# A reordered preamble with beta on GpSimd, and eight filling products between Q and N1A

**Profile.** How to read it: one execution, slowest core, us unless ns; L and a number is a source line. 1 busy time by engine, 2 the same in 40 slices (tenths; PEclk the granted TensorE clock), 3 DMA queues, 4 the chain that set the end, 5 groups by cost and what they waited for, 6 DMA issues and landing times. The chain is left out here.

```text
span 361.8 us, 7660 instructions
## 1 busy us (share of the span) xinstructions
PE 341.0 (94%) x1608; PEld 275.5 (76%) x1608; DVE 254.9 (70%) x509; ACT 228.3 (63%) x631; POOL 176.8 (49%) x277
## 2 busy tenths in 40 slices
PE   6799669599999999999999999999999999999994
PEld 6756235488888888888888888888888888888882
DVE  2659776787777777777777777777777777777643
ACT  1023554577777777777777777777777777776640
POOL 1203243555555556555555565555555555555420
PEclk9899959899999999999999999999999999999999
DMA  7997924678888978988798888888888888886532
GB/s 200 392 355 187 355 85 130 164 207 251 245 247 247 253 241 234 257 252 240 228 263 253 242 235 255 238 251 235 256 238 252 233 260 234 256 241 197 172 121 88
DMA packets 55603, 84.00 MB, mean 232 GB/s; under 512 B 23953, under 2 KB 24338, under 8 KB 54946
## 3 DMA queue, kind: packets, MB, share of 16 engines
q1 hardware_dynamic: 48512, 64.51, 60.1%
q0 software_dynamic: 5296, 18.91, 17.4%
q10 hardware_dynamic: 1778, 0.40, 0.5%
HBM read 62.03 MB, written 21.76 MB: 232 GB/s over the span
## 5 line engine op out<-in xcount | busy, mean ns | idle before, releaser
L421 PE MATMUL bank<-n,x_hl 128*128 128x512 f32 x768 | 189.5, 395 | 0.0
L421 PEld LDWEIGHTS bank<-n,x_hl 128*128 128x128 f32 x768 | 140.3, 189 | 28.8
L885 POOL TENSOR_TENSOR zs<-zw 128x128 f32<-128x128 f32 x64 | 46.3, 724 | 111.2 <-DVE zw L716 111.1
L726 DVE SCALAR_TENSOR_TENSOR out_sb<-s_sb,beta_cols,bank 128x512 f32<-128x512 f32 x64 | 47.8, 747 | 65.8 <-issue 48.0
L861 POOL DMA_INDIRECT r_sb<-r_table,r_at x64 | 65.4, 1023 | 10.1 <-issue 3.7
L385 PE MATMUL bank<-g_hl,l_hl 128*128 128x512 f32 x192 | 54.5, 392 | 1.6 <-DVE g_hl L582 1.6
L472 ACT CAST w_b<-w_table 128x64 fp32r x128 | 25.4, 243 | 48.4 <-issue 48.3
L582 DVE TENSOR_TENSOR x_hl<-x_f,x_hl 128x512 fp32r<-128x512 f32 x64 | 49.6, 775 | 4.6 <-ACT x_hl L489 3.0
L502 ACT CAST g_hl<-bank 128x512 fp32r<-128x512 f32 x64 | 37.3, 582 | 16.0 <-PE bank L426 15.9
L466 ACT CAST u_sb<-u_table 128x256 fp32r x128 | 45.5, 402 | 0.5 <-issue 0.3
L582 DVE TENSOR_TENSOR g_hl<-bank,g_hl 128x512 fp32r<-128x512 f32 x64 | 43.8, 684 | 0.9 <-ACT g_hl L502 0.9
(11 more groups left out here) (104 smaller groups left out, 309.1 us busy)
## 6 DMA issues: line engine op xcount, KB each, us to landing
x_f<-xt SPq DMA_DIRECT2D x64, 256.0 KB, 2.9
s_sb<-sum_batch SPq DMA_DIRECT2D x128, 128.0 KB, 3.6
out<-out_sb SPq DMA_DIRECT2D x64, 256.0 KB, 3.2
w_f<-w_batch SPq DMA_DIRECT2D x32, 128.0 KB
r_table<-r_sb SPq DMA_DIRECT2D x2, 1024.0 KB, 5.8
w_batch<-w_rows SPq DMA_DIRECT2D x1, 1792.0 KB, 10.6
u_table<-wpt SPq DMA_DIRECT2D x2, 512.0 KB, 6.4
wbase_sb<-wbase SPq DMA_DIRECT2D x1, 1024.0 KB, 9.5
```

The costliest lines, as they stand in the source:

```text
L421: nc.tensor.matmul(g_ps[even][:, :], x_hl[j][:, k, xp, :], n13[:, k, np_, :], start=(k == 0 and xp == 0 and np_ == 0), stop=False)
L726: nc.vector.scalar_tensor_tensor(out_sb[slot], s_sb[slot][:, :], beta_cols[:, bass.ds(t, 1)], out_ps[even][:, :], ALU.mult, ALU.add).then_ ...
L885: nc.gpsimd.tensor_tensor(zs[even][:, :], zw[even][:, 0:128], zw[even][:, 128:256], ALU.add).then_inc(zs_ready, 1)
```

**Old kernel.**

| what | value |
| --- | --- |
| median of 3 runs | 364.38 us (363.13 to 364.73) |
| time of the profiled execution | 363.89 us |
| its span | 361.8 us |
| TensorE busy | 341.0 us (94%) |
| VectorE busy | 254.9 us (70%) |
| ScalarE busy | 228.3 us (63%) |
| GpSimd busy | 176.8 us (49%) |
| TensorE busy from 40 to 45, 45 to 50, 50 to 55 us | 1.93, 1.55, 5.00 us |
| granted clock of TensorE in these three | 0.90, 0.50, 0.58 |
| TensorE busy from 65 to 70 and from 70 to 80 us | 1.60 and 10.00 us |
| TensorE busy and granted clock from 80 to 300 us | 220.00 us, 1.00 |

**Computes.**

```python
def reference(x, itok_B_0_7, fside_8xS_0, itok_B_0_3, itok_B_1_198, itok_B_0_6, ...):
    # x (128, 64, 512) f32; the itok arrays hold one index for each of the 128 batches
    def _L0_cond_ref(x, subjects, weights, bias):          # weights (8, 64, 64)
        out = jnp.einsum('bct,bcd->bdt', x, weights[subjects])
        return out + bias[subjects][:, :, None]

    def _L1_cond_ref(x, W_base, Wt, A, B_w, Wp, scaling, adapter_idx):   # 4 adapters of rank 16
        base = jnp.einsum('bsi,oi->bso', x, W_base)
        h = jnp.einsum('bsi,ji->bsj', x, Wt)
        z = jnp.einsum('bsj,brj->bsr', h, A[adapter_idx])
        l = jnp.einsum('bsr,bor->bso', z, B_w[adapter_idx])
        lora_out = jnp.einsum('bso,po->bsp', l, Wp) * scaling[adapter_idx][:, None, None]
        return base + lora_out

    def _L2_cond_ref(x, conditions, weights):              # weights (200, 64, 64)
        return jnp.einsum('bct,bcd->bdt', x, weights[conditions])

    def _L3_cond_ref(x, W, A, Bm, scalings, adapter_idx):  # 8 adapters of rank 16
        H = jnp.einsum('btd,od->bto', x, W)
        xa = jnp.einsum('btd,brd->btr', x, A[adapter_idx])
        delta = jnp.einsum('btr,bor->bto', xa, Bm[adapter_idx])
        return H + delta * scalings[adapter_idx][:, None, None]

    x = x + _L0_cond_ref(x, itok_B_0_7, ...)
    x = x + _L1_cond_ref(x, ..., itok_B_0_3)
    x = x + _L2_cond_ref(x, itok_B_1_198, ...)
    x = x + _L3_cond_ref(x, ..., itok_B_0_6)
    return x
```

**Modification.** All of it lies before the first pair and in the first two pairs, but for the order of two instructions at the very end.

- TensorE: eight products of a constant tile (128x128 of ones) come between the products for Q and those for N1A. N1A is made from W_base without the identity, which VectorE adds to the result, so that it waits for the load alone. The second product of Q and A3 is replaced by a transpose of the first. The third product of n13 comes behind the column sums v, and the first z product ahead of the second channel product.
- Loads: the scales, conditions and subjects come as one small array on SyncE's queue. The first 16 rows of W2 are gathered by themselves, stored, and fetched for two groups ahead of the stores of the R table; all rows are gathered once these are stored, and the rest is stored behind two fetches of x.
- ScalarE: the registers with the first subjects and combinations are loaded early, and the W0 table and the first W0 copies come ahead of the casts into the table of u.
- beta: GpSimd multiplies, adds and folds; before, GpSimd multiplied and VectorE reduced. The last chunk and the fold lie in the first pair, and the transpose of beta on TensorE behind the second pair.
- The low part of the last pair's g comes ahead of the move of the second last pair's output.

```diff
+FILL = 8
 PEEL = 2
...
@@ -224,6 +227,7 @@
             for i in range(2):
                 chunk = slice(KT // 2 * i, KT // 2 * (i + 1))
                 sp.dma_start(wpt_sb[:, chunk, :], wpt[:, chunk, :]).then_inc(wpt_loaded[i], 16)
+            sp.dma_start(small_sb[:, :], small).then_inc(loaded["small"], 16)
             sp.dma_start(a3t_sb, a3t).then_inc(loaded["a3t"], 16)
             sp.dma_start(wbase_sb[:], wbase).then_inc(loaded["wbase"], 16)
             sp.dma_start(n3_sb[:], w3t).then_inc(loaded["w3t"], 16)
@@ -257,18 +261,18 @@
 
             for j in range(GP):
                 fetch_x(j, j)
-            first = 2 * 2 * GP
             sp.wait_ge(w2_plus_i, 1)
-            sp.dma_start(w2_batch[0:first, :], w2_rows[0:first, :]).then_inc(w2_first_stored, 16)
+            sp.dma_start(w2_batch[0:FIRST, :], w2_rows[0:FIRST, :]).then_inc(w2_first_stored, 16)
+            sp.wait_ge(w2_first_stored, 16)
+            for h in range(2):
+                fetch_w2(h, h)
             store_r_table(0, r_hi_ready, r_hi, q3_hi)
-            sp.wait_ge(w2_first_stored, 16)
-            fetch_w2(0, 0)
             store_r_table(1, r_lo_ready, r_lo, q3_lo)
-            fetch_w2(1, 1)
-            sp.dma_start(w2_batch[first:B, :], w2_rows[first:B, :]).then_inc(w2_stored, 16)
             for t in range(GP, GP + 2):
                 sp.wait_ge(x_ready, t - GP + 1)
                 fetch_x(t, t - GP)
+            sp.wait_ge(w2_plus_i, 2)
+            sp.dma_start(w2_batch[FIRST:B, :], w2_rows[FIRST:B, :]).then_inc(w2_stored, 16)
             sp.wait_ge(w2_stored, 16)
             sp.wait_ge(sum_ready, 1)
             sp.dma_start(sum_batch, sum_f).then_inc(sum_stored, 16)
...
@@ -328,14 +332,15 @@
             def both_q(k):
                 return q_sb[:, k, :, :].rearrange("p a b -> p (a b)")
 
+            for _ in range(FILL):
+                nc.tensor.matmul(bank[6][:, 0:128], ones[:, :], ones[:, :], start=True, stop=True)
             pe.wait_ge(loaded["a3t"], 16)
-            pe.wait_ge(n1_ready, 1)
+            pe.wait_ge(loaded["wbase"], 16)
             for m in range(KT):
                 last = accumulate(bank[4][:, cols(m)], lambda k: wbase_sb[:, k, cols(m)], lambda k: a3t_sb[:, k, :])
             last.then_inc(pg_done, 1)
             pe.wait_ge(q_ready, KT)
             accumulate(bank[5][:, 0:128], lambda k: a3t_sb[:, k, :], both_q).then_inc(qa_done, 1)
-            accumulate(bank[6][:, 0:128], both_q, lambda k: a3t_sb[:, k, :]).then_inc(qat_done, 1)
             for k in range(KT):
...
@@ -347,12 +352,15 @@
                 nc.tensor.matmul(bank[ac][:, :], qa_sb[:, 2 * ac:2 * ac + 2, :].rearrange("p a b -> p (a b)"),
                                  q3_sb, start=True, stop=True).then_inc(r_done, 1)
 
-            pe.wait_ge(qat_ready, 1)
+            pe.wait_ge(qa_rows_ready, 1)
+            nc.tensor.matmul(bank[5][0:E1 * RK, 128:256], qa_rows[:, :], ident[:, :], start=True, stop=True).then_inc(qat_done, 1)
             pe.wait_ge(loaded["wt"], 16)
             pe.wait_ge(loaded["a1t"], 16)
             for m in range(KT):
                 last = accumulate(bank[6][:, 64 * m:64 * m + 64], lambda k: wt_sb[:, k, cols(m)], lambda k: a1t_sb[:, k, :])
             last.then_inc(pg_done, 1)
+
+            pe.wait_ge(n1_ready, 1)
...
@@ -388,17 +396,19 @@
 
             n13_product(0)
             n13_product(1)
-            n13_product(2)
             pe.wait_ge(ones_r_ready, 1)
             pe.wait_ge(pg_ready, 1)
+            pe.wait_ge(qat_ready, 1)
             accumulate(bank[5][:, 0:2 * RANKS], lambda k: ones_r[:, :], lambda k: pg[:, :, k, :]).then_inc(v_done, 1)
+            n13_product(2)
             pe.wait_ge(pg_f_ready, 2)
             channel_products(0, 0, 0)
             n13_product(3)
+            pe.wait_ge(pick_e_ready, 1)
+            nc.tensor.matmul(bank[4][:, 0:B], qat_sb[:, :], pick_e[0:64, :], start=True, stop=True).then_inc(picked_done, 1)
+            pe.wait_ge(n13_ready, 1)
+            z_product(0, 0, 0)
             channel_products(0, 0, 1)
-            pe.wait_ge(pick_e_ready, 1)
-            nc.tensor.matmul(bank[4][:, 0:B], qat_sb[0:64, :], pick_e[0:64, :], start=True, stop=True).then_inc(picked_done, 1)
-            z_product(0, 0, 0)
             pe.wait_ge(qn_ready, 1)
             for k in range(KT):
                 pe.wait_ge(n13_ready, k + 1)
@@ -431,7 +441,7 @@
                         l_product(t - 1, 1 - even, GP - 1, 1 - parity, h - 1)
                     if j < 2 and before_end(h, 1):
                         channel_products(h + 1, 1 - parity, j)
-                    if isinstance(h, int) and t == 0:
+                    if isinstance(h, int) and t == 1:
                         pe.wait_ge(beta_ready, 2)
                         pe.wait_ge(sum_ready, 1)
                         nc.tensor.matmul(bank[7][:, 0:B], beta_f[:, :, :].rearrange("p o c -> p (o c)"), ident[:, :],
@@ -442,15 +452,10 @@
...
         @block.scalar
         def _(act):
-            act.dma_start(scale1_sb[:, :], scale1.to_broadcast([128, E1])).then_inc(loaded["scales"], 16)
-            act.dma_start(scale3_sb[:, :], scale3).then_inc(loaded["scales"], 16)
-            act.dma_start(cond_at[:, :], conditions).then_inc(loaded["cond"], 16)
-            act.dma_start(subj_at[:, :], subjects.rearrange("o b -> b o")).then_inc(loaded["subj_at"], 16)
-            act.dma_start(adapters_sb[:, :, :], adapters.to_broadcast([128, 2, B])).then_inc(loaded["adapters"], 16)
             act.dma_start(subj_i[:, :], subjects).then_inc(loaded["subjects"], 16)
             for copy in range(2):
-                act.dma_start(w0_f[64 * copy:64 * copy + 64, :, :], w0t.rearrange("s d c -> d s c")
-                              ).then_inc(loaded["w0"], 16)
+                act.dma_start(w0_f[64 * copy:64 * copy + 64, :, :], w0t).then_inc(loaded["w0"], 16)
+            act.dma_start(adapters_sb[:, :, :], adapters.to_broadcast([128, 2, B])).then_inc(loaded["adapters"], 16)
 
             def load_subjects(h, j):
                 return nc.values_load_multi_w_load_instructions(
@@ -508,16 +513,23 @@
 
             act.wait_ge(ones_ready, 1)
             nc.scalar.copy(ones_r[:, :], ones[:, :]).then_inc(ones_r_ready, 1)
+            act.wait_ge(loaded["subjects"], 16)
+            first_subjects = [load_subjects(0, j) for j in range(GP)]
+            act.wait_ge(combo_ready, 1)
+            first_combos = [load_combos(t) for t in range(2)]
+            act.wait_ge(w0_f_ready, 1)
+            nc.scalar.copy(w0_table[:, :, :], w0_f).then_inc(w0_hi_ready, 1)
             act.wait_ge(q3_ready, 1)
             nc.scalar.copy(q3_hi, q3_sb).then_inc(r_hi_ready, 1)
             for ac in range(E3 // 2):
                 act.wait_ge(r_f_ready, ac + 1)
                 nc.scalar.copy(r_hi[:, ac, :], r_f[:, ac, :]).then_inc(r_hi_ready, 1)
+            x_high(0, 0, 1)
             act.wait_ge(pg_f_ready, 2)
             nc.scalar.copy(pg[:, 0, :, :], pg_f[:, :, :]).then_inc(pg_hi_ready, 1)
-            act.wait_ge(w0_f_ready, 1)
-            nc.scalar.copy(w0_table[:, :, :], w0_f).then_inc(w0_hi_ready, 1)
-            x_high(0, 0, 1)
+            act.wait_ge(w0_table_ready, 1)
+            for j in range(GP):
+                pair_w0(first_subjects[j], 0, j)
             act.wait_ge(pg_ready, 1)
             act.wait_ge(r_lo_ready, 5)
             for hl in range(2):
@@ -526,28 +538,21 @@
                         u_table[:, :, k, hl, 0:RK].rearrange("p (a e) r -> p a e r", e=E1),
                         pg[:, hl, k, 0:E1 * RK].rearrange("p (o e r) -> p o e r", o=1, e=E1).to_broadcast([128, E3, E1, RK])
                     ).then_inc(u_table_ready, 1)
-            act.wait_ge(loaded["subjects"], 16)
-            act.wait_ge(w0_table_ready, 1)
-            for j in range(GP):
-                pair_w0(load_subjects(0, j), 0, j)
+            n13_high(0)
             w2_high(0, 0)
-            n13_high(0)
-            act.wait_ge(combo_ready, 1)
             act.wait_ge(u_table_ready, 4 * KT)
-            gather_u(load_combos(0), 0, 0)
+            gather_u(first_combos[0], 0, 0)
             n13_high(1)
             x_high(1, 1, 1)
             n13_high(2)
-            gather_u(load_combos(1), 1, 1)
-            for j in range(2):
-                pair_w0(load_subjects(1, j), 1, j)
+            gather_u(first_combos[1], 1, 1)
+            x_high(2, 2, 1)
             n13_high(3)
             z_swap(0, 0)
             l_high(0, 0)
-            for j in range(2, GP):
+            w2_high(1, 1)
+            for j in range(GP):
                 pair_w0(load_subjects(1, j), 1, j)
-            x_high(2, 2, 1)
-            w2_high(1, 1)
             act.wait_ge(sum_done, 1)
             nc.scalar.copy(sum_f, bank[7][:, :]).then_inc(sum_ready, 1)
 
...
@@ -605,7 +610,7 @@
             nc.vector.tensor_tensor(r_row[:, 0:1], r_row[:, 0:1], row_f[:, :], ALU.add).then_inc(r_row_ready, 1)
             dve.wait_ge(r_row_ready, 7)
 
```

(160 more changed lines are left out.)

**Effect.** New time over old: 0.9979, so close to no change.

The changed kernel takes 363.05 us as the median of 20 runs (361.72 to 364.10), and the kernel before, run beside it, 363.71 us (362.78 to 364.73). The ratio is 0.9979 with a 95% interval of 0.9969 to 0.9988: 0.2% faster, where 354.4 us was forecast. The profiled execution took 361.90 us, with a span of 360.2 us against 361.8 us.

The account below looks back on a forecast made before the run. TensorE, busy without a gap from 70 us on, was taken to set the end, so gains lie before that. Gains of 13.6 us less 3.6 us taken back leave 10 us: 364.4 - 10 = 354.4 us, range 350.0 to 360.0.

Parts of the forecast that it names:

- The gather of W2 in steps: Before pg_f: full gather starts only after the first 16 rows are stored, VectorE waits for it; estimated cost 1 to 4 us.
- VectorE's wait for the small gather: Before VectorE completes N3: VectorE also waits for the gather of the first 16 rows of W2; no separate size given.
- The way to a slower kernel that the forecast named: Full gather lands around 45 us; pg_f, u table, first z over 10 us later; about 367 us; slower given 0.03.
- The products for beta on GpSimd: VectorE's beta reductions move to GpSimd: 3.9 us gain; GpSimd's multiply, add and fold in first pair may cost 1 us.
- The wait of 6.5 us for w2_b: TensorE's wait for the first split W2, largest term: expected to go with early registers, W0 copied ahead, W2 fetched ahead.
- The 2.7 us of slow matmuls behind that wait: Eight products behind the first split W2, 6.19 us against 3.5 us: should keep their clock without idle time; 2.7 us gain.
- The wait of 3.9 us for z_lo: TensorE's wait for z_lo, attributed to VectorE's reductions for beta, which move to GpSimd: 3.9 us gain.
- The swapped end: At the kernel's end, the swapped order of instructions gives about 0.5 us.
- The fill: Eight products in TensorE's idle time before N1A; may speed its 32 matmuls of 5.43 us, but counted as nothing.

**Why the prediction was wrong.**

The forecast was a gain of 10 us, and the measured one is 0.7 us (363.05 against 363.71 us). The main cause: the change put two new costs on the path that ends in the first z, and together they are worth up to 14 us. With W2 gathered once and seven of the eight chunks of beta left out on GpSimd the kernel takes 348.86 us, against 363.05 us. Part of that is work that somebody has to do. With nothing left out, the single gather alone gives back 6.5 to 6.7 us, and the reductions for beta put back on VectorE alone give back 3.3 to 4.1 us (from the medians and from the ratios).

**The gather of W2 in steps.** The forecast named VectorE's wait for the small gather and gave it no price; for the full gather it counted 1 to 4 us. In its sum the two stand as 2.6 us together. What happened: the gather of 16 rows, 256 KB, took 8.45 us from its start at 9.53 us, while the DMA engines were fully busy with the first loads (share 1.03 from 10 to 20 us). VectorE waits for it ahead of everything else (6.91 us), so N3 was done at 22 us instead of 17 us. TensorE stood idle for 4.07 us, and its granted clock was 0.53 (close to its level of 1.2 GHz) from 20 to 25 us, so the eight matmuls of QN took 6.52 instead of 3.60 us. Behind it the store of these rows (7.12 us) and the full gather (10.12 us) followed one after the other, and held pg_f (the f32 left factors, from which the table of u is cast) until 35.9 us, 2.6 us later than before. VectorE's wait of 0.61 us there looks harmless only because all before it was late too: in the kernel without the fill, where QN ended 1.65 us earlier, this wait was 2.51 us and pg_f came no earlier. The way to a slower kernel that the forecast named, a full gather that lands at 45 us, did not come about; it landed at 35.7 us. With W2 gathered once, as in the kernel before, and all else changed, the kernel took 356.52 us, 1.85% of the old kernel's time (6.7 us) faster than the changed one. In it GpSimd's products begin at 27.5 instead of 36.1 us, which is part of that gain; the small gather's wait and the chain behind it were not measured apart.

**The products for beta on GpSimd.** This is the step that failed by most: 2.9 us of net gain were forecast for it, and taking it back gained 3.3 to 4.1 us. The forecast took VectorE's reductions off as 3.9 us of gain and charged 1 us for GpSimd's part in the first pair. It didn't ask what runs on VectorE while GpSimd computes, and it priced that at nothing. GpSimd was busy from 36.1 to 48.6 us with hardly a break, and VectorE's work from SBUF was stretched in that time: a subtraction of 128x512 from 0.69 to 1.76 us, the eight casts into the table of u from 2.77 to 8.54 us. Everything up to the first w2_b stands behind them on VectorE. With the first seven chunks left out the kernel took 354.97 us, 2.28% of the old time (8.3 us) less; with the products held back until the casts were done the casts took 2.77 us again, but the products then ended later, TensorE waited 8.68 us for the first z, and the kernel took 363.65 us; with the reductions back on VectorE the kernel took 359.77 us. So the 8.3 us are best read as the price of having the seven chunks on GpSimd ahead of the first z, whether they stretch VectorE's work or come late. Two subtractions that read PSUM took 1.27 us beside the products, and 1.28 us in the kernel without them. The kernel before had shown the stretch already: its four subtractions for the low part of R took 4.19 us beside GpSimd's first two products, and 2.49 us in the changed kernel, where GpSimd was idle then.

The Trainium skill has a rule for this in its page "SBUF — State Buffer", section "Who interferes with whom". VectorE's copies and casts in the two-port mode contend with GpSimd for a shared port pair, and whoever issues first holds it for the whole instruction while the other is blocked. VectorE's operations with two SBUF inputs contend with a GpSimd instruction that reads SBUF. By that rule each cast, if it runs in that mode, waits for the GpSimd operation under way. The trace agrees: the median of the eight casts is 1.262 us (0.412 to 1.510 us) against 0.423 us, near the 1.10 to 1.37 us of GpSimd's single operations, and two subtractions with an operand in PSUM took 1.27 us beside GpSimd, where one takes 0.68 us alone.

**The wait of 6.5 us for w2_b** (the first W2, split into its high and low part) was to vanish. Of its old causes the register loads did go: ScalarE's last w0_b copy ended at 39.1 us instead of 47.1 us. But w2_b also stands behind VectorE's casts, and they became the later of the two. 4.29 us were left.

**The 2.7 us of slow matmuls behind that wait** were to come back. They hung on the wait: with 4.29 us of idle time in front, the eight products took 5.23 us. In the kernel with the seven chunks left out, where there was no wait, they took 3.60 us. The term was right and its condition was not met.

**The wait of 3.9 us for z_lo** fell to 1.03 us. By the wait alone this term was nearly right, but GpSimd's work for it cost more elsewhere. What is left isn't GpSimd's: the mask was ready at 60.0 us, and ScalarE came to z_hi at 65.24 us, behind eight w0_b copies with a register load of 0.80 us after every second one.

**The swapped end** gave 0.8 us (the wait before the last products fell from 1.59 to 0.81 us), against 0.5 us forecast.

**The fill** was counted as nothing, and that held: without it the kernel took 362.65 us. It makes N1A 0.11 us earlier and no shorter, since without it N1A took 3.81 us as well.

**What to carry to other kernels.**

Work that is moved from VectorE to GpSimd isn't free because GpSimd is idle: look up what VectorE does from SBUF in the stretch where it will run, and count those operations at two to three times their length if they stand on the path (here 0.69 became 1.76 us, and 2.77 became 8.54 us). The operation that waits for a first small piece of a load shouldn't stand at the head of a list on which everything depends: at the head of VectorE's it delayed by 5 us all that stood behind it, and gather, store and gather again became one chain of 26 us that ended at 35.7 us. (Another place for it was not tried.) When several waits meet at one point, removing the latest one is worth only the distance to the next, so that all of them have to be placed by their new times before a gain is added up.

**What was not expected of the hardware.**

- Eight casts of 128x512 from SBUF to SBUF took 2.77 us alone and 8.54 us beside GpSimd's products, and ScalarE's casts of the same size beside them stayed at 4.26 us for eight in both cases.
- GpSimd pays too: a sum of 128x512 took 1.33 us beside VectorE's casts and 1.87 us beside its subtractions.
- The gather of 16 rows (256 KB) took 8.45 us and that of all 128 rows (2 MB) 10.12 us: in the loaded first 20 us the small one was hardly quicker for an eighth of the bytes.
- N1A took 3.81 us at a granted clock of 1.00 both with eight fill products ahead of it and with a gap of 1.44 us there, so filling that gap bought nothing. In the kernel before, N1A stood behind a wait of 2.06 us, the granted clock was 0.59 from 12.6 to 16.5 us, and it took 5.43 us. Behind waits of 4.07 us (with the fill) and 3.65 us (without it) QN's eight matmuls took 6.52 and 5.18 us; with no wait they took 3.60 us.
